# Value products of an attention kernel: two key tiles in every second slot

## What was changed

The value products are no longer issued in every slot but in the second and the fourth slot of a unit, each time for two key tiles one behind the other. The wait for the bank moves with them to the second slot. Number and operands of the products stay the same.

```diff
-                if c == VALUES_AT and not (first and g == 0):
-                    if j == 0:
+                if c == VALUES_AT and j % 2 and not (first and g == 0):
+                    if j == 1:
                         wait(pe, s_outT, u - 1)
-                    done = pe_values_sum(j, (g + 1) % 2, w_par, w_group)
+                    for t in (j - 1, j):
+                        done = pe_values_sum(t, (g + 1) % 2, w_par, w_group)
                     if j == TILES - 1:
                         done.then_inc(s_pv, 1)
```

## The program it belongs to

```python
scores = jnp.einsum('bhqd,bhkd->bhqk', q, k) / np.sqrt(HEAD_DIM)
weights = jax.nn.softmax(scores, axis=-1)
out = jnp.einsum('bhqk,bhkd->bhqd', weights, v)
...
x = x + _layernorm(_L0_attn_ref(_layernorm(x, axis=-1), L0_attn_Wq, L0_attn_Wk, L0_attn_Wv), axis=-1)
x = x + _layernorm(_L0_ffn_ref(_layernorm(x, axis=-1), ...), axis=-1)
```

## Baseline

| what | value |
|---|---|
| time of the profiled execution | 930.1 us |
| its span in the trace | 928.3 us |
| TensorE matmul busy | 824.3 us (89%) |
| VectorE busy | 649.8 us (70%) |
| ScalarE busy | 499.2 us (54%) |
| value products (line 483) on the chain that ended last | 11% |
| score and keyed products on that chain | 10% and 10% |

### Its profile

How to read it: one execution, slowest core, us unless ns; L and a number is a source line. 1 busy time by engine, 2 the same in 40 slices (tenths; PEclk the granted TensorE clock), 3 DMA queues, 4 the chain that set the end, 5 groups by cost and what they waited for, 6 DMA issues and landing times.

```text
span 928.3 us, 16764 instructions
## 1 busy us (share of the span) xinstructions
PE 824.3 (89%) x4714; PEld 467.7 (50%) x4715; DVE 649.8 (70%) x1639; ACT 499.2 (54%) x1141; POOL 349.7 (38%) x521
## 2 busy tenths in 40 slices
PE   4599999999899999899999983349999999999994
PEld 2223333333333333333333221249988888888893
DVE  1487777977777877778778823746777777777773
ACT  2136767777667767667777682124444444444440
POOL 2122025413414425244253042034555555555542
PEclk9659999999999999999999997569999999999997
DMA  2604115123232241241242359521111111111110
GB/s 87 141 2 124 40 38 144 70 64 98 70 91 70 70 109 52 70 131 47 68 119 69 152 224 354 204 57 36 48 52 50 50 51 51 49 50 51 49 36 0
DMA packets 55395, 77.42 MB, mean 83 GB/s; under 512 B 11743, under 2 KB 45411, under 8 KB 53027
## 3 DMA queue, kind: packets, MB, share of 16 engines
q1 hardware_dynamic: 48617, 60.80, 20.8%
q0 software_dynamic: 4992, 14.43, 5.2%
q10 hardware_dynamic: 1728, 1.57, 0.8%
HBM read 38.63 MB, written 13.50 MB: 56 GB/s over the span
## 4 chain that ended last, share of the span: by engine, by line
PE 49%; DVE 14%; DMA 11%; issue 11%; ACT 5%; DVEq 4%; POOL 3%; SPq 1%; POOLq 0%; ACTq 0%
PE value_bank L483 11%; PE score_bank L469 10%; PE keyed_bank L476 10%; DMA out<-attn,index_now 9%; PE misc L424 5%; DVE row_max L990 5%; PE misc L433 3%; DVEq L302 3%; ACT store L822 2%; PE score_bank L644 2%; DMA store<-parts 2%; DVE scoreT L1127 1%; POOL slot_rstd L1366 1%; PE misc L443 1%; DVE slot_stats L1135 1%
## 5 line engine op out<-in xcount | busy, mean ns | idle before, releaser
L990 DVE TENSOR_REDUCE row_max<-score_bank 128x1 f32<-128x512 f32 x512 | 333.1, 681 | 109.3 <-PE score_bank L469 105.7
L822 ACT ACTIVATE store<-keyed_bank 128x512 f32<-128x512 f32 x512 | 291.7, 603 | 172.8 <-PE keyed_bank L476 166.2
L469 PE MATMUL score_bank<-store 96*128 96x512 bf16 x512 | 205.2, 403 | 15.8 <-DMA store<-parts 9.1
L476 PE MATMUL keyed_bank<-store 99*128 99x512 bf16 x512 | 197.3, 388 | 13.1 <-ACT store L822 11.6
L469 PEld LDWEIGHTS score_bank<-store 96*128 96x128 bf16 x512 | 50.4, 99 | 176.1 <-DVE row_max L990 127.2
L483 PE MATMUL value_bank<-store,values 128*32 128x512 f32 x1024 | 135.7, 604 | 0.1
L871 ACT ACTIVATE rows<-score_bank,params_now 128x128 f32<-128x128 f32 x236 | 67.3, 368 | 59.1 <-PE score_bank L644 59.1
L476 PEld LDWEIGHTS keyed_bank<-store 99*128 99x128 bf16 x512 | 49.9, 98 | 94.0 <-ACT store L822 73.7
L1304 POOL TENSOR_TENSOR parts<-rest,parts 128x512 bf16<-128x512 f32 x32 | 36.7, 1156 | 108.5 <-ACT parts L786 107.4
L653 PE MATMUL keyed_bank<-store,rows 128*128 x320 | 72.4, 379 | 0.0
L1356 POOL DMA_INDIRECT parts<-rows_dram,index_now x39 | 54.7, 1402 | 41.6 <-DVE index_now L1120 38.6
(11 more groups left out here) (144 smaller groups left out, 1208.8 us busy)
## 6 DMA issues: line engine op xcount, KB each, us to landing
store<-parts SPq DMA_DIRECT2D x180, 128.0 KB, 2.4
rows_dram<-rows SPq DMA_DIRECT2D x8, 1024.0 KB, 4.7
store<-w2t SPq DMA_DIRECT2D x8, 1024.0 KB, 6.7
store<-w1t SPq DMA_DIRECT2D x8, 1024.0 KB, 14.4
x_in<-x SPq DMA_DIRECT2D x8, 512.0 KB, 4.1
x_res<-x SPq DMA_DIRECT2D x8, 512.0 KB, 3.6
store<-parts ACTq DMA_DIRECT2D x12, 128.0 KB, 4.4
store<-max_parts SPq DMA_DIRECT2D x96, 4.0 KB, 1.7
```

Of the source, the lines that this page charges most:

```text
L469: nc.tensor.matmul(score_bank[bank][:], QS[0:STACK, par, head, t * P:(t + 1) * P], KS[0:STACK, par, head, :], start=True, stop=True).then_ ...
L476: nc.tensor.matmul(keyed_bank[i % 2][:], KS[0:FULL, par, head, t * P:(t + 1) * P], QS[0:FULL, par, head, :], start=True, stop=True).then_i ...
L822: nc.scalar.activation(probs[:, g % 2, j, c, :], keyed_bank[i % 2][:], ACT.Exp).then_inc(s_exp, 1)
L990: nc.vector.reduce_max(row_max[:, k, i:i + 1], score_bank[score_place(i)[0]][:], AX).then_inc(s_rowmax, 1)
```

## Forecast, written ahead of the run

It took TensorE to set the pace in the attention. About 22 us lost against 14 gained made +8 us, rounded down to +6 because some waits exist already: 936 us, range 918 to 951.

## Timing with the edit

Change in run time: +3.0%.

The changed kernel takes 956.71 us (median of four runs, 954.40 to 958.82), against 928.77 us for the kernel before (925.94 to 932.29). The ratio is 1.030, with a 95% interval of 1.025 to 1.035: it is 28 us slower.

The account below looks back on a forecast made before the run.

Parts of the forecast that it names:

- The saving, 0.23 us for a merged pair, 14 us in all: In the attention, each merge of two value bursts saves TensorE 0.23 us; 62 merged pairs make 14 us.
- three stretches of two slots, of the eight in a batch, keep the saving: In about three of a batch's eight pairs, the projections hide the unevenness, so these keep their 0.23 us.
- The loss, 0.3 to 1.0 us in five light stretches, 22 us in all: In a batch's five light pairs TensorE stalls 0.3 to 1.0 us more: about 40 x 0.55 = 22 us lost.
- On both consumers: In the light pairs, TensorE's added stalls of 0.3 to 1.0 us come from waiting on both VectorE and ScalarE.
- A burst of about 2.1 us drains both: In the attention, a burst of about 2.1 us outlasts the queued work of VectorE (2.0 us) and ScalarE (1.2 us).

## Review

### Why the prediction was wrong

The prediction was 936 us, with a range of 918 to 951; it came out at 956.7. It had the right trade, a saving on TensorE against lost overlap with the engines behind it, and priced the second term too low: it forecast 22 us of lost overlap, and the 28 us that were lost on balance, together with the 14 us that it counted as saved, make about 42.

**The main cause of the 28 us** is lost overlap between TensorE and ScalarE. A keyed product of TensorE feeds an exponential of ScalarE, and between these ScalarE does other jobs; value products occupy TensorE alone, and ScalarE needs nothing of them while they run. Issued in every slot, they gave ScalarE the time for that slot's exponentials and jobs. Issued in every second slot, they let ScalarE run dry in the slot with two key tiles (1.79 us idle in one stretch), and TensorE waits for it in the slot with none (1.76 us in the same stretch). A keyed product waits for the exponential of the tile two before it, as there are two banks for keyed products; no run had more banks, so that a third would help is not shown. The number that shows the cause: with the exponentials cut to half the columns, an ordinary batch (one of the six between the first and the last) is 0.58 us faster with the products in every second slot, where with whole exponentials it is 2.53 us slower; over the whole kernel the loss falls from 28 to 5.7 us.

**The saving, 0.23 us for a merged pair, 14 us in all.** The size was right: from the sixth to the eighth of a batch's 16 slots, where the projections keep TensorE busy and it waits for ScalarE once, 0.2 us before as after, the change brings 10.21 - 9.96 = 0.25 us. The Trainium skill, "TensorEngine Tiling (Array Packing)", section "Key Properties", says that a change of tiling mode drains TensorE; by that rule, one entry and one exit fewer is what a merge saves, and the trace agrees in that both ends cost: before the change the next score product follows 1.00 us behind the start of the value products of one key tile, which need 0.86 us where several tiles follow each other, and these start 0.31 instead of 0.22 us behind the product ahead of them. No run sets the drain itself apart. But the prediction let three stretches of two slots, of the eight in a batch, keep the saving, and only this one did.

**The loss, 0.3 to 1.0 us in five light stretches, 22 us in all.** This is the step that failed. A light stretch is one of two slots without the projections that keep TensorE busy. Adding the 0.23 us that was saved to each stretch's difference, the new waits of an ordinary batch are 0.55, 0.29, 1.10, 0, 1.09, 0.53, 0.31 and 0.52 us, together 4.4 us where five times 0.55 = 2.75 us was forecast. Seven stretches lose and not five, and two of them more than the upper bound. The term set ScalarE's eight exponentials (4.8 us) against TensorE and none of ScalarE's other jobs; from the eighth slot to the tenth there are six of these between the exponentials, and ScalarE is busy 6.66 us.

**"On both consumers".** VectorE has no part in it in the ordinary batches: with its maxima cut to half the columns (682 to 420 ns each), each of the eight stretches keeps its length to 0.01 us. VectorE kept up well enough with the three banks that it has; ScalarE, with two banks and its other jobs between the exponentials, did not.

**"A burst of about 2.1 us drains both".** ScalarE does run dry, but the long burst is not needed for the loss of an ordinary batch. With the two key tiles set apart again inside the same slot, so that no burst was longer than before, the kernel still took 952.5 us and an ordinary batch 65.79 us, against 65.85 with the long burst. By this comparison the long burst itself is about even there: what it saves, 8 x 0.23 = 1.84 us a batch, it costs again in waits. (In the last batch it is not: 52.7 us against 48.8 with the tiles apart.) What costs 2.5 us a batch is that a slot without value products follows one with two. Moving two of ScalarE's jobs out of the slot without into the slot with brought the stretch around them from 8.67 to 8.04 us. The Trainium skill, "Perfetto Trace Analysis", section "Optimization Strategy", says that where the busiest engine changes over time, interleaving the regimes can help; the trace agrees by the reverse, since the change takes such an interleaving apart and loses 2.53 us a batch.

**What the prediction left out.** It priced all batches alike. In the last batch half of the slots have no score products, TensorE has little to do between bursts, and ScalarE's exponentials fill the time: that batch alone lost 8.1 us, and with the old arrangement in it alone the kernel came down to 948.2 us. Part of that was the clock of TensorE, which fell there (below). Another 3.7 us were lost at three places between batches, after the third, fourth and fifth. There VectorE or ScalarE stands for 2 to 3 us in every kernel without a wait that the profile shows, and TensorE waits for it. Two of these places took 10.35 and 11.28 us after the change for 8.28 and 9.22 before, and at these two the granted clock fell only after the change. Why it fell is open.

### What to carry to other kernels

Work that keeps one engine busy and asks nothing of its partners is the time in which the partners catch up. Before bunching it, compare the engines slot by slot and not over the stage, and count every job of the partner: with two buffers between them, one stretch here took 8.67 us where TensorE needed 6.9 and ScalarE 6.7. The saving of a bunch (0.23 us a pair here) was kept where the bunching engine was the busiest by far, in the projection slots; elsewhere part of the loss came back when jobs of the other engine moved under the bunch.

### What the runs showed of the hardware

The granted clock of TensorE fell in the last batch, where it had stayed at 1.00 before the change. There the changed kernel's TensorE idles 0.47 to 0.58 us ahead of three keyed products within 3 us, and then this follows in its timeline:

```profile
556.87 0.39 PE L476 MATMUL keyed_bank<-store 99*128 99x512 bf16 x1 [0.47 <-ACT store L823]
557.85 0.39 PE L476 MATMUL keyed_bank<-store 99*128 99x512 bf16 x1 [0.58 <-ACT store L823]
558.07 0.28 PE L439 MATMUL misc<-cst,row_max 128*16 128x128 f32 x1
558.82 1.09 PE L476 MATMUL keyed_bank<-store 99*128 99x512 bf16 x2 [0.47 <-ACT store L823]
559.71 1.06 PE L443 MATMUL misc<-cst,outT 128*128 128x128 f32 x4
560.56 1.30 PE L476 MATMUL keyed_bank<-store 99*128 99x512 bf16 x2
561.79 3.64 PE L483 MATMUL value_bank<-store,values 128*32 128x512 f32 x16
```

The burst of 16 takes 3.64 us, where it takes 1.92 at full clock, and the granted clock of 560 to 570 us is 0.67: part of these microseconds ran at 1.2 GHz and part at 2.4. The next two bursts take 3.23 and 2.43 us, so that the three give away 1.72 + 1.31 + 0.51 = 3.5 of the 8.1 us of that batch. With one key tile in every slot of the last batch the clock stayed at 1.00 in the same microseconds. So the arrangement cost a second time: the clock fell behind a slot that had neither score nor value products, and the bunched products then ran in part at the lower level. The same idle times, 0.47 and 0.58 us, stand in the kernel before at 536.00 and 536.97 us, with value products of one key tile at 537.45, and the clock stayed at 1.00. These runs do not tell which of the waits set off the fall.

The clock also fell at the turns between batches, where TensorE waits 1.4 to 2.5 us for an engine that stands. These are the stretches 16 to 2 with their granted clock:

```
turn after the   before         changed
third batch      10.96, 0.84    10.50, 0.88
fourth batch      8.28, 1.00    10.35, 0.84
fifth batch       9.22, 1.00    11.28, 0.74
```

After the fifth batch TensorE idles 2.45 us before the change and 2.41 us after; behind it a score product takes 0.39 us before and 0.63 us after, at the lower level. So the length of the wait alone does not decide. With halved exponentials it was the same: one fall in three with value products in every slot, three in three with them in every second.
